# Third norm, gated feed-forward and quantised layer merged into one block

**Profile.** How to read it: one execution, slowest core, us unless ns; L and a number is a source line. 1 busy time by engine, 2 the same in 40 slices (tenths; PEclk the granted TensorE clock), 3 DMA queues, 4 the chain that set the end, 5 groups by cost and what they waited for, 6 DMA issues and landing times. The chain is left out here.

```text
span 1810.8 us, 41166 instructions
## 1 busy us (share of the span) xinstructions
PE 1562.3 (86%) x17619; PEld 1299.9 (72%) x17620; DVE 1124.3 (62%) x1681; ACT 858.2 (47%) x1072; POOL 820.3 (45%) x947
## 2 busy tenths in 40 slices
PE   7589999999999998488999999999999999975834
PEld 6457777777777776367887888788888878864712
DVE  6557777777777752644656656565665657434397
ACT  4324555455455541544565546555554655423135
POOL 0147768876877750544524343454424444301000
PEclk9869999999999998688898988999888899976956
DMA  5232122212222100111111110111111021101010
GB/s 215 55 56 46 37 49 52 46 37 55 46 46 43 37 2 1 55 27 40 36 28 37 39 33 16 40 36 38 31 34 37 13 51 19 46 7 48 17 45 24
DMA packets 202993, 73.36 MB, mean 41 GB/s; under 512 B 184188, under 2 KB 193468, under 8 KB 201532
## 3 DMA queue, kind: packets, MB, share of 16 engines
q1 hardware_dynamic: 202812, 70.74, 16.8%
HBM read 43.18 MB, written 8.39 MB: 28 GB/s over the span
## 5 line engine op out<-in xcount | busy, mean ns | idle before, releaser
L893 DVE TENSOR_REDUCE a_chunk_max<-a_ps_r 128x1 f32<-128x402 f32 x512 | 287.4, 575 | 124.3 <-PE a_ps_r L712 113.6
L850 ACT ACTIVATE a_probs<-a_ps_s 128x1024 f32<-128x1024 f32 (+1 forms) x208 | 213.2, 1025 | 260.1 <-PE a_ps_s L740 250.4
L1903 DVE SCALAR_TENSOR_TENSOR d_conv<-d_pj,d_tap_cols,d_conv 128x504 f32<-128x504 f32 x336 | 245.3, 733 | 64.7 <-ACT d_conv L1701 56.6
L657 POOL TENSOR_TENSOR a_probs_lo<-a_probs 128x1024 bf16<-128x1024 f32 x128 | 241.0, 1892 | 69.1 <-ACT a_probs L850 68.7
L712 PE MATMUL a_ps_r<-a_k_both,a_q_twice 128*128 128x402 f32 x512 | 205.0, 407 | 30.1 <-DVE a_chunk_max L893 18.8
L739 PE MATMUL a_ps_s<-a_q_twice,a_k_both 128*128 128x512 f32 (+1 forms) x416 | 176.8, 425 | 0.0
L740 PE MATMUL a_ps_s<-a_q_max,a_k_hi 72*128 72x512 f32 (+1 forms) x416 | 165.3, 397 | 0.0
L756 PE MATMUL a_ps_acc<-a_v_hi,a_probs 128*128 128x65 bf16 (+1 forms) x1664 | 152.4, 195 | 0.2
L757 PE MATMUL a_ps_acc<-a_v_lo,a_probs 128*128 128x64 bf16 (+1 forms) x1664 | 150.2, 194 | 0.0
L712 PEld LDWEIGHTS a_ps_r<-a_k_both,a_q_twice 128*128 128x128 f32 x512 | 100.1, 196 | 65.5 <-DVE a_chunk_max L893 31.9
L1701 ACT ACTIVATE d_conv<-d_pj,d_tap_cols 128x512 f32<-128x512 f32 x112 | 76.5, 683 | 116.7 <-PE d_pj L1384 116.5
(11 more groups left out here) (358 smaller groups left out, 3946.5 us busy)
## 6 DMA issues: line engine op xcount, KB each, us to landing
f_wts<-in_L_xattn_packed_dram SPq DMA_DIRECT2D x8, 1056.0 KB, 14.2
a_q_twice<-q_split SPq DMA_DIRECT2D x32, 256.0 KB, 5.9
a_k_hi<-a_k_both SPq DMA_DIRECT2D x16, 400.2 KB, 3.9
a_kv<-in_ctx_dram SPq DMA_DIRECT2D x16, 384.0 KB
a_q_max<-q_split SPq DMA_DIRECT2D x16, 256.0 KB, 3.4
d_raw_qk<-in_L_attn_qk_dram SPq DMA_DIRECT2D x16, 256.0 KB, 2.7
inv_back<-d_inv_both SPq DMA_DIRECT2D x16, 256.0 KB, 2.0
d_x_both<-inv_back SPq DMA_DIRECT2D x128, 32.0 KB, 2.4
```

Source lines behind the costliest of these rows:

```text
L657: nc.gpsimd.tensor_tensor(probs_lo[0:w, g % LO_RING, :], probs[0:w, g % RING, :], upper[0:w, g % RING, :], ALU.subtract).then_inc(s["lo_po ...
L850: nc.scalar.activation(probs[0:width(k), g % RING, :], ps_s[g % 2][0:width(k), :], ACT.Exp).then_inc(s["exp_done"], 1)
L893: nc.vector.tensor_reduce(chunk_max[:, rows, c:c + 1], bank[:, 0:MC], AX_X, ALU.max).then_inc(freed[u % 2], 1)
L1903: ins = nc.vector.scalar_tensor_tensor(out=dst, in0=src[:, :, 0:T - d], scalar=taps[:, col, TAPS - 1 - d:TAPS - d], in1=dst, op0=ALU.mult, ...
```

**Old kernel.**

- time, median of 3 runs: 1809.74 us (1804.64 to 1818.94)
- profiled execution: 1812.67 us, span 1810.8 us
- PE busy: 1562.3 us (86%)
- DVE busy: 1124.3 us (62%)
- ACT busy: 858.2 us (47%)
- POOL busy: 820.3 us (45%)

**Computes.**

```python
# tail of _L0_attn_ref: h2 = x + o
ff = rmsnorm(h2, rms2_w)
out = h2 + jax.nn.silu(ff @ W1) * (ff @ W3) @ W2      # INTER = 704
# _L0_ffn_ref, on _layernorm(x)
def simple_rms_norm(x, dim):
    rms = jnp.sqrt(jnp.mean(x * x, axis=-1, keepdims=True) + EPS_RMS)
    return x / rms * dim ** (-0.5)
def activation_quant(x):
    scale = 127.0 / jnp.clip(jnp.max(jnp.abs(x), axis=-1, keepdims=True), EPS_Q)
    return jnp.clip(jnp.round(x * scale), -128, 127) / scale
def weight_quant(w):
    return jnp.sign(w) * jnp.mean(jnp.abs(w))
def bit_linear(x, w, b, dim_in):
    x_q = activation_quant(simple_rms_norm(x, dim_in))
    return jnp.einsum('bsd,od->bso', x_q, weight_quant(w)) + b
h = bit_linear(x, w1, b1, DIM)            # 256 -> 1024
h = jax.nn.gelu(h, approximate=False)
return bit_linear(h, w2, b2, INNER)       # 1024 -> 256
```

**Change tried.** The three blocks become one (`feed_forward_phase`). The host packs W1 and W3 (padded to 768 columns) into three pieces, W2, and one array of the two biases and the norm weight for all partitions, and hands the two quantised weight matrices over transposed; all loads are issued at the start of the block. Signs are made on Pool (two comparisons and a subtraction per matrix). Tokens go in two halves of 4 tiles through norm, up, down, row quantisation and hidden product, and the work of the halves is interleaved in a fixed order on each engine; sums of squares of the hidden rows come from ScalarE's accumulation. `norm_phase` is removed. Core of the diff, cut:

```diff
+def feed_forward_phase(nc, w, ident, hi, lo, total, resid, out):
...
+            for k in range(PIECES):
+                sp.dma_start(piece(raw13, k), w["w13"][k]).then_inc(s[f"w13_loaded{k}"], 16)
...
+            sp.dma_start(raw2[:].rearrange("p i n -> p (i n)"), w["w2"]).then_inc(s["w2_loaded"], 16)
+            sp.dma_start(raw_a[:], w["a"]).then_inc(s["a_loaded"], 16)
+            sp.dma_start(raw_b[:], w["b"]).then_inc(s["b_loaded"], 16)
...
+            need(pool, "hi_ready", 2 * DCH)
+            need(pool, "lo_ready", 2 * DCH)
...
+                need(pool, loaded, 16)
+                need(pool, "signed", k)
+                nc.gpsimd.tensor_scalar(flat_g, raw[:], 0.0, None, ALU.is_gt).then_inc(s["positive"], 1)
+                nc.gpsimd.tensor_scalar(flat_n, raw[:], 0.0, None, ALU.is_lt).then_inc(s["negative"], 1)
...
+                nc.gpsimd.tensor_tensor(sign[:].rearrange("p c n -> p (c n)"), flat_g, flat_n, ALU.subtract).then_inc(s["signed"], 1)
...
+            turn(0)
+            turn(1)
+            for k in range(IC + 1):
+                up(k)
+            mean_sizes()
+            for n in range(HALF):
+                down(n)
+            for k in range(IC + 1, STEPS):
+                up(k)
+            turn_rows(0)
+            hidden(0)
+            hidden(1)
+            for n in range(HALF, NT):
+                down(n)
+            hidden(2)
+            hidden(3)
+            turn_rows(1)
+            turn_hidden(0)
+            turn_hidden(1)
+            hidden(4)
+            project_down(0)
...
+                nc.scalar.activation(junk, act_h[:, n % HALF], ACT.Square, accum_out=s2[:, 1, n:n + 1]).then_inc(s["sq_ready"], 1)
...
+            rows_square(0)
+            for k in range(8, 10):
+                silu(k)
+                p_copy(k)
+            rows_root(0, 0)
+            silu(10)
+            p_copy(10)
+            rows_root(0, 1)
+            silu(11)
+            p_copy(11)
+            rows_whole(0)
...
+            def centre(half):
+                t = tiles(half)
+                need(dve, "added", HALF * (half + 1))
+                need(dve, "signed", 2)
...
+            p_rest(7)
+            centre(0)
+            product(8)
+            p_rest(8)
+            largest(0)
+            rows_variance(0)
+            product(9)
+            p_rest(9)
+            rows_second(0)
+            product(10)
+            p_rest(10)
+            rows_scale(0)
+            product(11)
+            p_rest(11)
+            rows_copy(0)
             hidden(0)
             hidden(1)
...
+            hidden_max(0)
+            hidden_max(1)
+            for n in range(HALF, NT):
+                add(n)
+            centre(1)
+            hidden(2)
+            hidden(3)
+            largest(1)
+            rows_variance(1)
...
-            norm_phase(nc, "n3_", total, ident, hi, lo, centre=False, channel_weight=delta["rms2_w"])
-            swiglu_phase(nc, delta, hi, lo, total, resid)
-        quantised_phase(nc, ins["L0_ffn_w1"], ins["L0_ffn_b1"], ins["L0_ffn_w2"], ins["L0_ffn_b2"], ident, resid, out)
...
+            feed_forward_phase(nc, feed, ident, hi, lo, total, resid, out)
...
+    a = w1.T.reshape(DCH, P, INNER).transpose(1, 0, 2).reshape(P, -1)
+    b = w2.T.reshape(NC, P, D).transpose(1, 0, 2).reshape(P, -1)
```

More of the change, by code:

```diff
@@ L86, in chained @@
     return run
[L92 to L182, removed]
@@ new lines, in feed_forward_phase, with need, tiles, over_row @@
+        s = {k: m.sem("e_" + k) for k in names}
+        block = ctx.enter_context(nc.Block())
+        def need(eng, name, count):
+            if count > 0:
+                eng.wait_ge(s[name], count)
+        def tiles(half):
+            return slice(half * HALF, (half + 1) * HALF)
+        def over_row(v):
+            return v.unsqueeze(2).to_broadcast([P, HALF, D])
+        def piece(t, k):
+            return t[:, 2 * k:2 * k + 2].rearrange("p i t c n -> p (i t c n)")
+        def hidden_bank(n):
+            return ps_h if n % 2 == 0 else ups[0]
@@ L2184, in _ @@
[L2184 to L2198, removed]
@@ L2323, in _ @@
             nc.gpsimd.memset(ones[:], 1.0).then_inc(s["ones_ready"], 1)
-            pool.wait_ge(s["biases"], 32)
-            pool.wait_ge(s["centred"], 1)
-            nc.gpsimd.tensor_tensor(resid[:], resid[:], b2_rows[:].unsqueeze(1).to_broadcast([P, NT, D]), ALU.add).then_inc(s["bias_added"], 1)
+            for half in range(2):
+                t = tiles(half)
+                nc.gpsimd.tensor_tensor(resid[:, t, :], resid[:, t, :], total[:, t, :], ALU.add).then_inc(s["summed"], 1)
+            need(pool, "hi_ready", 2 * DCH)
@@ new lines, in _ @@
+            need(pool, "lo_ready", 2 * DCH)
+            flat_g, flat_n = (t[:].rearrange("p n d -> p (n d)") for t in (sqs, rows))
+            for k, (raw, sign, loaded) in enumerate(((raw_a, sign_a, "a_loaded"), (raw_b, sign_b, "b_loaded"))):
+                need(pool, loaded, 16)
+                need(pool, "signed", k)
+                nc.gpsimd.tensor_scalar(flat_g, raw[:], 0.0, None, ALU.is_gt).then_inc(s["positive"], 1)
+                nc.gpsimd.tensor_scalar(flat_n, raw[:], 0.0, None, ALU.is_lt).then_inc(s["negative"], 1)
+                need(pool, "positive", k + 1)
+                need(pool, "negative", k + 1)
+                nc.gpsimd.tensor_tensor(sign[:].rearrange("p c n -> p (c n)"), flat_g, flat_n, ALU.subtract).then_inc(s["signed"], 1)
@@ new lines, in _, with turn, up, down @@
+            for half in range(2):
+                t = tiles(half)
+                need(pool, "centred", half + 1)
+                nc.gpsimd.tensor_tensor(resid[:, t, :], resid[:, t, :], b2_rows.unsqueeze(1).to_broadcast([P, HALF, D]), ALU.add).then_inc(s["bias_added"], 1)
+        @block.tensor
+        def _(pe):
+            def turn(half):
+                need(pe, "normed", half + 1)
+                for c in range(DCH):
+                    need(pe, "lo_ready", DCH * (half - 1) + c + 1)
+                    for n in range(HALF):
+                        last = nc.tensor.transpose(ps_h[:, c, n * P:(n + 1) * P], rows[:, half * HALF + n, c * P:(c + 1) * P], ident[:])
+                    last.then_inc(s["turned"], 1)
+            def up(k):
+                half, c = divmod(k, IC)
+                need(pe, "w_ready", c // 2 + 1)
+                need(pe, "lo_ready", DCH * (half + 1))
+                need(pe, "prod_ready", k - 1)
+                toks = slice(half * 512, half * 512 + 512)
+                for t in range(2):
+                    terms = [(x, y, ch) for ch in range(DCH) for x, y in ((w13_hi, hi), (w13_hi, lo), (w13_lo, hi))]
+                    for q, (x, y, ch) in enumerate(terms):
+                        last = nc.tensor.matmul(ups[k % 2][:, t, :], x[:, c, t, ch, :], y[:, ch, toks], start=(q == 0), stop=(q == len(terms) - 1))
+                last.then_inc(s["up_done"], 1)
+            def down(n):
+                need(pe, "w2_ready", 1)
+                need(pe, "p_lo_ready", IC * (n // HALF + 1))
+                need(pe, "added", n - 1)
+                o = (n % HALF) * P
+                terms = [(x, y, c) for c in range(IC) for x, y in ((p_hi, w2_hi), (p_hi, w2_lo), (p_lo, w2_hi))]
+                for q, (x, y, c) in enumerate(terms):
+                    last = nc.tensor.matmul(down_bank(n), x[:, c, o:o + P], y[:, c, :], start=(q == 0), stop=(q == len(terms) - 1))
+                last.then_inc(s["down_done"], 1)
+            def mean_sizes():
+                need(pe, "sizes_ready", 2)
+                need(pe, "lo_ready", 2 * DCH)
+                nc.tensor.matmul(ps_h[:, 0, 0:2], ones[:], sizes[:], start=True, stop=True).then_inc(s["sizes_summed"], 1)
+            def turn_rows(half):
+                need(pe, "x_q_ready", half + 1)
+                out_ = turn_bank(0)
+                for n in range(HALF):
+                    for c in range(DCH):
+                        last = nc.tensor.transpose(out_[:, DCH * n + c], x_q[:, n, c * P:(c + 1) * P], ident_b[:])
+                last.then_inc(s["rows_turned"], 1)
+            def hidden(n):
+                need(pe, "xt_ready", n // HALF + 1)
+                need(pe, "signed", 1)
+                need(pe, "h_used", n - 1)
+                if n == 0:
+                    need(pe, "size_read", 1)
+                if n == 1:
+                    need(pe, "prod_ready", STEPS - 1)
+                for a in range(2):
+                    for c in range(DCH):
+                        last = nc.tensor.matmul(hidden_bank(n)[:, a, :], xt[:, n, c, :], sign_a[:, c, a * 512:(a + 1) * 512], start=(c == 0), stop=(c == DCH - 1))
+                last.then_inc(s["h_done"], 1)
+            def turn_hidden(n):
+                need(pe, "h_q_ready", n + 1)
+                need(pe, "ht_ready", n - 1)
+                if n == 0:
+                    need(pe, "xt_ready", 2)
+                if n == 1:
+                    need(pe, "prod_ready", STEPS)
```

(316 more changed lines are left out.)

363 lines of the change are left out of this document (94 added, 269 removed).

**Predicted.** In the last 180 us no single engine limits for long: TensorE paces the feed-forward, VectorE and ScalarE relay in the quantised layer. 14 + 17 + 20 - 9 = 42 us gained, so 1768 us, 1744 to 1788 in 8 of 10 cases.

**Outcome.** The edit saved 0.64% of the run time.

The kernel after took 1804.22 us (median of 20 runs, 1792.47 to 1808.04) against 1816.34 us before (20 runs, 1804.64 to 1821.04): ratio 0.9936, 95% interval 0.992 to 0.9951, or about 12 us. The forecast was 42 us. The profiled execution took 1803.51 us with a span of 1801.8 us, 9.0 us less than before.

A forecast was written before the change was run, and what follows sets the result against it.

The forecast's parts named there:

- The head: Norm start to first up matmul, 25.5 us: weight load issued beside the norm, in halves, expected about 11; 14 us gained.
- Transfer and signs go under the matmuls: Between the two layers, a 27.5 us chain: transfer, signs and half the row work hidden under matmuls; about 17 us gained.
- The quantised layer: Last layer: sums of squares (9.8 us) to ScalarE, sign work and part of hidden work leave the end; 20 us gained.
- More table loads and waits of the engines on each other: Cost: about six more ScalarE table loads of 1.28 us, plus VectorE and ScalarE waiting on each other; about 9 us.
- The way to the slower side: Pool comparisons four times slower hold first centring and matmuls by about 75 us: 1843 us; slower overall given 0.04.

**Why the prediction was wrong.**

The direction was right and the size was not: 1768 us was forecast, 42 us less than the 1809.74 known then; the kernel gained 12 us, 1816.34 to 1804.22 (ratio 0.9936, 0.992 to 0.9951).

**The main cause.** Two losses inside the merged block give 30 us of its gain back, each shown alone. They are measured on the stretch from the last sum of the delta rule to the end, 182.9 us before the change and 174.2 after. The larger: Pool's six sign passes, 1643 to 1675 us of the span, hold VectorE's operations with two SBUF inputs. Twelve low parts of the up products took 18.3 us with the passes and 8.3 without; with those of the weights VectorE lost 16.3 us. With the signs made by ScalarE instead, the stretch fell from 174.2 to 156.6 us and the kernel to 1788.09 us; with Pool doing the same passes into scratch that nobody reads, the stretch was 171.7 us and the kernel 1802.38 us. The smaller: the fixed order of hidden tiles 4 to 7, where ScalarE's Gelu of a later tile stood ahead of the copy that TensorE waited for. With that order alone altered, the stretch fell to 159.5 us and the kernel to 1792.53 us. With both edits it was 144.1 us and 1778.07 us: 38.8 us of the stretch saved, near the 42 forecast. That is not a proof of the sum: this is another kernel than the one forecast, its median saves 34 us (1778.07 against 1812.02 for the kernel before, run beside it), and not every term was measured by itself.

**Point by point.**

- The head, 14 us from loads issued beside the norm and from halves: right. From the last sum of the delta rule to the first up matmul 27.8 us passed before and 13.5 after.
- "Transfer and signs go under the matmuls", about 17 us: this is the step that failed. Whether Pool's passes would be done in time was worked out, and rightly: 34 us ending near 1676 us, measured 1675.1, and the first centring began at 1694.59, so it did not wait. What the passes cost the other engines while they run was put at nothing, without a reason. They cost about 17 us, as much as the term itself.
- Part of that loss is TensorE's clock. After up steps with gaps, in which TensorE was busy for 6.18 us of the 10 from 1660 to 1670, the granted clock was 0.67 from 1670 to 1680 us, a mean between its two levels of 1.2 and 2.4 GHz. In the chain of the kernel after, the first down tile takes 4.18 us:

```profile
1677.74 4.18 PE s_down L2200 x18
1681.92 2.93 PE q_ps_turn L2200 x18
1684.85 2.16 PE s_down L2200 x18
```

  With the signs on ScalarE the granted clock stayed at 1.00 from 1650 to 1690 us, and the first two down tiles took about 2.6 us less together:

```profile
1664.83 2.39 PE s_down L2189 x18
1667.21 2.16 PE q_ps_turn L2189 x18
```

- The quantised layer, 20 us from sums of squares moved to ScalarE and from work that leaves the end: as a term of its own it isn't shown, because half of the row work and two hidden tiles moved ahead of the last add of the feed-forward. From that add to the end 95.5 us passed before and 69.6 after, 25.9 less, and 56.6 with both edits. But ahead of it, the moved work used up the gain of the head: from the last sum of the delta rule to that add 87.4 us passed before, 104.6 after, and 87.4 with the signs on ScalarE.
- More table loads and waits of the engines on each other, 9 us in all: mis-sized. There were five more loads of 1.28 us, near the six forecast, which leaves little of the 9 us for waits; but the order of tiles 4 to 7 alone cost 14.7 us of the stretch, 13.9 of them from the first hidden product on.
- The way to the slower side, Pool comparisons at four times the cost of a scalar multiply: it did not happen. The comparisons took 5.36 to 5.75 us, under the 6.3 estimated from a 512-element row.

The Trainium skill, SBUF — State Buffer, section "Who interferes with whom", states that a VectorE instruction with two SBUF inputs contends with a GpSimd instruction that reads SBUF, and that one with at most one SBUF input outside the two-port modes does not. The trace agrees: 1.33 to 4.03 us against 0.69 for the first kind, and 0.68 throughout for the product with an input in PSUM.

**What to carry to other kernels.**

Work moved to an idle engine is free only if it shares nothing with the engine that paces the stage: beside long Pool passes, look for VectorE's operations with two SBUF operands, and price those by what they wait, not Pool by when it is done. When two batches are interleaved by hand, follow one tile around all engines and ask at each whether something later stands in front of it; a loop that closes over three engines sets its own period, here up to 9.0 us from one tile to the next, whatever the busy shares say. To settle such a suspicion, keep the suspected work and throw its result away.

**What was unexpected of the hardware.**

VectorE's low part of 512 columns ended 0.54 us after the end of a Pool subtraction, twice (1656.10 + 3.68 against 1654.47 + 4.77; 1671.87 + 3.73 against 1670.49 + 4.57): it seems to have waited for the whole Pool instruction and then streamed. Beside Pool's comparisons it got free earlier. If each operation is taken to stream at its time without the passes (0.69 us, 1.76 for the weights of 1536 columns, 2.37 for two of 1024), the four that ran into a comparison started to stream 1.88 us before the comparison's recorded end each time: 1662.49 + 1.33 - 0.69 against 1659.40 + 5.61, and likewise 1665.12, 1649.60 and 1643.24. This is an estimate from these rows. Two small operations with one input were slow as well, though no run tried them apart. Beside Pool's addition at the head of the block, a tensor_scalar on 128x4 elements took 0.43 and 1.15 us, where later ones of that size took 0.17, and the second ended 0.02 us after the addition (1630.29 + 4.65):

```profile
1632.23 0.43 DVE L2414 TENSOR_SCALAR s_st<-s_st 128x4 f32<-128x4 f32 x1
1632.57 1.21 DVE L2413 TENSOR_REDUCE s_st<-s_sqs 128x4 f32<-128x1024 f32 x1
1633.81 1.15 DVE L2414 TENSOR_SCALAR s_st<-s_st 128x4 f32<-128x4 f32 x1
```

ScalarE made the signs of 2048 columns in 1.89 us, against 15 to 16 us for Pool's three passes, and between the Silu steps it needed no further table load: nine from the norm to the end, as without it.
